# Queries among the value projections, and first scores ahead of the group weights, in a one-core token tower

## The diff under test

Each engine's list is reordered; the operations stay. The first four queries go into the last steps of the second loop and take the banks 0, 1, 2 and 7 that `mixed` leaves; their first two rounded copies go into ScalarE's loop. Two queries of the second sequence follow, then the transposes of the first group weights, then the scores of tile 0, which no longer wait for the group weights and need only the first two remainders. The last two queries stand behind those scores, ahead of the group product. On VectorE the second normalisation, the last two remainders and the factors of `alpha` move behind the product of tile 0.

```diff
@@ -299,7 +299,13 @@
 
         def gwT_bank(j):
 
-            return bank(j if j < GTS else 4 + j - GTS)
+            return bank(3 + j if j < GTS else 4 + j - GTS)
+
+        QUERY_BANK = [0, 1, 2, 7, 5, 6, 7, 5]
+
+        def query_bank(j):
+
+            return bank(QUERY_BANK[j])
 
         PER_PASS = 2
         FIRST_PASS = KT + 1
@@ -769,6 +775,24 @@
                 product(bank(5 + i % 2)[:, 0:W2N], lambda h, n: X1H[b][0:n, h, c], lambda h, n: X1L[b][0:n, h, c],
                         vAh, vAl, vB1, vB2).then_inc(m["pr_filled"], 1)
 
+            def query(j):
+                blk, c0 = divmod(j, 2)
+                w = slice(P, XC) if c0 else slice(0, P)
+                if j < QPS:
+                    pe.wait_ge(m["x1_ready"], NT - QPS + j + 1)
+                    pe.wait_ge(m["h_taken"], NT - QPS + j + 1)
+                elif j < QPS + 2:
+                    pe.wait_ge(m["pr_taken"], NT - 1 + j - QPS)
+                else:
+                    pe.wait_ge(m["qpl_taken"], (QPS, QPS + 1)[j - QPS - 2])
+                d = query_bank(j)
+                b, n = half_of(blk)
+                mm(d, kAh[:, w], X1H[b][:, 0, n], start=True, stop=False)
+                mm(d, kAl[:, w], X1H[b][:, 0, n], start=False, stop=False)
+                mm(d, kAh[:, w], X1L[b][:, 0, n], start=False, stop=False)
+                mm(d, kB1[:, w], X1H[b][:, 1, n], start=False, stop=False)
+                mm(d, kB2[:, w], X1L[b][0:DB + 2, 1, n], start=False, stop=True).then_inc(m["qp_filled"], 1)
+
             pe.wait_ge(m["xl_ones"], 1 + NB)
             for s in range(NT + 5):
                 if s < NT:
@@ -783,28 +807,17 @@
                     prepare("vB2", at["vA"] + 1)
                 if 5 <= s:
                     value_proj(s - 5)
-
-
-            def query(j):
-                blk, c0 = divmod(j, 2)
-                w = slice(P, XC) if c0 else slice(0, P)
-                if j >= 4:
-                    pe.wait_ge(m["qpl_taken"], j - 3)
-                elif j >= 1:
-                    pe.wait_ge(m["pr_taken"], min(NT, NT - 2 + j))
-                d = bank(4 + j % 4)
-                b, n = half_of(blk)
-                mm(d, kAh[:, w], X1H[b][:, 0, n], start=True, stop=False)
-                mm(d, kAl[:, w], X1H[b][:, 0, n], start=False, stop=False)
-                mm(d, kAh[:, w], X1L[b][:, 0, n], start=False, stop=False)
-                mm(d, kB1[:, w], X1H[b][:, 1, n], start=False, stop=False)
-                mm(d, kB2[:, w], X1L[b][0:DB + 2, 1, n], start=False, stop=True).then_inc(m["qp_filled"], 1)
+                if s > NT:
+                    query(s - NT - 1)
+
 
             def gw_T(j):
                 b, r = divmod(j, GTS)
                 pe.wait_ge(m["gw_ready"], b + 1)
                 if b:
-                    pe.wait_ge(m["qpl_taken"], 2 * QPS - 3 + r)
+                    pe.wait_ge(m["qpl_taken"], 2 * QPS)
+                else:
+                    pe.wait_ge(m["x1l_ready"], NT)
                 for q in range(4):
                     last = nc.tensor.transpose(gwT_bank(j)[:, q * P:(q + 1) * P], gw[:, 4 * j + q, :], ident[:])
                 last.then_inc(m["gwT_filled"], 1)
@@ -818,20 +831,19 @@
                     last = mm(d, gw[:, i, :], pr[:, i, 1:1 + D], start=(k == 0), stop=(k == KT - 1))
                 last.then_inc(m["u_filled"], 1)
 
-            for j in range(2 * QPS - 2):
+            for j in range(QPS, QPS + 2):
                 query(j)
             for j in range(GTS):
                 gw_T(j)
-            for j in range(2 * QPS - 2, 2 * QPS):
-                query(j)
 
             def scores(i, held):
                 b, k = divmod(i, KT)
                 n = slice(k * P, (k + 1) * P)
                 if k == 0:
-                    pe.wait_ge(m["qpl_taken"], QPS * (b + 1))
-                    pe.wait_ge(m["gwT_taken"], GTS * (b + 1))
+                    pe.wait_ge(m["qpl_taken"], QPS * b + 2)
                     pe.wait_ge(m["x1l_zeroed"], b + 1)
+                if k == KT // 2:
+                    pe.wait_ge(m["qpl_taken"], QPS * b + 4)
                 if i >= 1:
                     pe.wait_ge(m["s_copied"], i)
                 if held:
@@ -845,8 +857,15 @@
                     mm(d, qB[b][:, n], X1H[b][:, 1, c], start=False, stop=False)
                     last = mm(d, qB[b][:, n], X1L[b][:, 1, c], start=False, stop=True)
                 last.then_inc(m["s_filled"], 1)
+                if i == 0:
+                    for j in range(QPS + 2, 2 * QPS):
+                        query(j)
+                if k == 0:
+                    pe.wait_ge(m["gwT_taken"], GTS * (b + 1))
                 if i >= 1:
                     pe.wait_ge(m["z_ready"], i)
+                else:
+                    pe.wait_ge(m["qpl_taken"], 3)
                 if held:
                     pe.wait_ge(m["l_copied"], held[1] + 1)
                 for hf in range(2):
@@ -1236,7 +1255,7 @@
                 blk, c0 = divmod(j, 2)
                 act.wait_ge(m["qp_filled"], j + 1)
                 b, n = half_of(blk)
-                sc.copy((qB if c0 else qAh)[b][:, n], bank(4 + j % 4)).then_inc(m["qph_taken"], 1)
+                sc.copy((qB if c0 else qAh)[b][:, n], query_bank(j)).then_inc(m["qph_taken"], 1)
 
             def gw_hi(j):
                 act.wait_ge(m["gwT_filled"], j + 1)
@@ -1269,19 +1288,19 @@
                     i = s - 6
                     act.wait_ge(m["pr_filled"], i + 1)
                     sc.copy(pr[:, i, :], bank(5 + i % 2)[:, 0:W2N]).then_inc(m["pr_taken"], 1)
+                if s in (NT + 3, NT + 4):
+                    query_hi(s - NT - 3)
             act.wait_ge(m["pr_taken"], NT)
             gelu_groups(1)
             exp_groups(0)
-            sc.activation(aw[:, 1:2], aw[:, 0:1], ACT.Exp, scale=-1.0).then_inc(m["alpha_exp"], 1)
-            for j in range(QPS):
+            for j in range(2, QPS):
                 query_hi(j)
             exp_groups(1)
-            for j in range(QPS, 2 * QPS - 2):
+            sc.activation(aw[:, 1:2], aw[:, 0:1], ACT.Exp, scale=-1.0).then_inc(m["alpha_exp"], 1)
+            for j in range(QPS, QPS + 2):
                 query_hi(j)
             for j in range(GTS):
                 gw_hi(j)
-            for j in range(2 * QPS - 2, 2 * QPS):
-                query_hi(j)
 
             def phi_parts(s):
 
@@ -1360,6 +1379,9 @@
             for s in range(NT + 1):
                 if s < NT:
                     biased_scores(s)
+                if s == 0:
+                    for j in range(QPS + 2, 2 * QPS):
+                        query_hi(j)
                 if s == 1:
                     for j in range(GTS, NB * GTS):
                         gw_hi(j)
@@ -1663,10 +1685,10 @@
                 b, n = half_of(blk)
                 dve.wait_ge(m["qph_taken"], j + 1)
                 if c0:
-                    v.tensor_tensor(qB[b][DB:P, n], bank(4 + j % 4)[DB:P, :], f(qB[b][DB:P, n]), ALU.subtract
+                    v.tensor_tensor(qB[b][DB:P, n], query_bank(j)[DB:P, :], f(qB[b][DB:P, n]), ALU.subtract
                                     ).then_inc(m["qpl_taken"], 1)
                 else:
-                    v.tensor_tensor(qAl[b][:, n], bank(4 + j % 4), f(qAh[b][:, n]), ALU.subtract).then_inc(m["qpl_taken"], 1)
+                    v.tensor_tensor(qAl[b][:, n], query_bank(j), f(qAh[b][:, n]), ALU.subtract).then_inc(m["qpl_taken"], 1)
 
             def gw_lo(j):
                 b, c = half_of(j)
@@ -1675,23 +1697,25 @@
                 v.tensor_tensor(gL[b][:, c], d, f(gD[b][:, c]), ALU.subtract)
                 v.tensor_tensor(gP[b][DB:P, c], d[DB:P, :], f(gD[b][DB:P, c]), ALU.subtract).then_inc(m["gwT_taken"], 1)
 
-            norm_groups(0)
             for j in range(2):
                 q_lo(j)
             shift_groups(1)
-            for j in range(2, QPS):
-                q_lo(j)
-            norm_groups(1)
-            for j in range(QPS, 2 * QPS - 2):
+            norm_groups(0)
+            for j in range(2, QPS + 1):
                 q_lo(j)
             for j in range(GTS):
                 gw_lo(j)
-            for j in range(2 * QPS - 2, 2 * QPS):
-                q_lo(j)
-            dve.wait_ge(m["alpha_exp"], 1)
-            link(v.tensor_scalar(aw[:, 2:3], aw[:, 1:2], 1.0, None, ALU.add))
-            link(v.reciprocal(aw[:, 2:3], aw[:, 2:3]))
-            link(v.tensor_tensor(aw[:, 3:4], aw[:, 1:2], aw[:, 2:3], ALU.mult))
+            q_lo(QPS + 1)
+
+            def behind_first_scores():
+
+                norm_groups(1)
+                for j in range(QPS + 2, 2 * QPS):
+                    q_lo(j)
+                dve.wait_ge(m["alpha_exp"], 1)
+                link(v.tensor_scalar(aw[:, 2:3], aw[:, 1:2], 1.0, None, ALU.add))
+                link(v.reciprocal(aw[:, 2:3], aw[:, 2:3]))
+                link(v.tensor_tensor(aw[:, 3:4], aw[:, 1:2], aw[:, 2:3], ALU.mult))
 
             def u_take(b):
 
@@ -1809,6 +1833,8 @@
                     x2_lo(KT + 1)
```

(2 more changed lines are left out.)

## The computation

```python
def _L0_attn_ref(x, W_qkv, b_qkv, W_proj, b_proj, W_gp, alpha):
    qkv = x @ W_qkv + b_qkv
    q, k, v = jnp.split(qkv, 3, axis=-1)
    attn_scores = jnp.einsum('bnd,bmd->bnm', q, k) * scale
    gw = jax.nn.softmax(jax.nn.gelu(v @ W_gp, approximate=False), axis=-1)
    group_weight = jnp.einsum('bng,bmg->bnm', gw, gw)
    attn_scores = jax.nn.softmax(attn_scores * group_weight, axis=-1)
    a = jax.nn.sigmoid(alpha)
    attn_weights = (1.0 - a) * attn_scores + a * group_weight
    out = jnp.einsum('bnm,bmd->bnd', attn_weights, v)
    return out @ W_proj + b_proj
...
h = _L0_tok_ref(x, ...)
h = h + _L0_attn_ref(_layernorm(h), ...)
h = h + _L0_ffn_ref(_layernorm(h), ...)
```

## Baseline

| | before |
|---|---|
| time, median of 3 (lowest to highest) | 470.39 us (470.22 to 473.29) |
| profiled execution: its time, its span | 471.55 us, 469.7 us |
| busy: PE, PE weight loads | 436.5 us (93%), 360.1 us (77%) |
| busy: DVE, ACT, POOL | 297.6 (63%), 228.7 (49%), 145.8 us (31%) |
| chain that ended last | PE 67%, DMA 12%, DVE 12%, issue 3%, POOL 3%, ACT 2% |

### Profiler output for the unedited kernel

One profiled execution on the slowest core, in us unless ns is written; L12 is line 12 of the kernel. 1 busy time (PEld: TensorE's weight loads), 2 busy tenths in 40 slices (PEclk: granted clock), 3 DMA queues, 4 the chain that ended last, 5 costly groups with the idle time before them and its releaser, 6 DMA issues.

```text
span 469.7 us, 8294 instructions
## 1 busy us (share of the span) xinstructions
PE 436.5 (93%) x3086; PEld 360.1 (77%) x3086; DVE 297.6 (63%) x776; ACT 228.7 (49%) x415; POOL 145.8 (31%) x235
## 2 busy tenths in 40 slices
PE   5989998898698999999999989999999899999995
PEld 2667755697477888888888878889985576877895
DVE  6489872684935486667777586767765333543564
ACT  4568632598523535553432384887875321222220
POOL 5878500374100037220002393003451332212310
PEclk9999999999978999999999999999999999999999
DMA  3343000200000000500000000001809999999504
GB/s 95 109 133 99 5 2 0 102 1 29 1 1 0 1 0 1 201 3 0 1 0 1 1 2 0 1 1 39 365 20 420 391 367 374 372 377 387 170 18 134
DMA packets 14231, 49.64 MB, mean 106 GB/s; under 512 B 3504, under 2 KB 8528, under 8 KB 9968
## 3 DMA queue, kind: packets, MB, share of 16 engines
q1 hardware_dynamic: 7584, 43.21, 24.6%
q0 software_dynamic: 2912, 3.37, 2.6%
q10 hardware_dynamic: 3696, 2.54, 1.7%
HBM read 45.94 MB, written 3.15 MB: 104 GB/s over the span
## 4 chain that ended last, share of the span: by engine, by line
PE 67%; DMA 12%; DVE 12%; issue 3%; POOL 3%; ACT 2%; SPq 0%; POOLq 0%; ACTq 0%
DMA w1r<-in_p_w 10%; PE ps L888 10%; PE ps L934 8%; PE ps L1091 6%; PE ps L1032 3%; PE ps L870 3%; PE ps L1061 2%; PE ps L914 2%; PE ps L842 2%; DMA tok<-in_L_tok_wte,ints 2%; PE ps L915 2%; PE ps L918 2%; PE ps L916 2%; PE ps L917 2%; PE ps L843 2%
## 5 line engine op out<-in xcount | busy, mean ns | idle before, releaser
L888 PE MATMUL ps<-pr,et 128*128 128x192 f32 x256 | 48.1, 340 | 2.1 <-DVE et L1744 1.6
L888 PEld LDWEIGHTS ps<-pr,et 128*128 128x128 f32 x256 | 42.7, 194 | 5.4 <-ACT et L1313 3.1
L1091 PE MATMUL ps<-ys,ct 128*128 128x192 f32 x256 | 45.2, 330 | 1.1 <-DMA ys<-ys_dram 1.1
L1911 DVE TENSOR_TENSOR res<-ps,res 128x384 f32<-128x384 f32 x64 | 35.7, 558 | 14.6 <-PE ps L1091 10.1
L1091 PEld LDWEIGHTS ps<-ys,ct 128*128 128x128 f32 x256 | 41.2, 190 | 4.5 <-issue 2.7
L495 POOL TENSOR_SCALAR ve<-mv 128x1 f32<-128x1 f32 x32 | 12.1, 380 | 94.6 <-DVE mv L1759 53.3
L579 POOL DMA_DIRECT2D ys<-ys_dram x32 | 19.7, 619 | 69.4 <-DMA ys_dram<-ysb 67.8
L1302 ACT ACTIVATE scs<-ps,pr 128x1024 f32<-128x1024 f32 x16 | 17.9, 1116 | 37.8 <-PE ps L846 37.8
L1429 ACT ACTIVATE hs<-ps 128x384 f32<-128x384 f32 x16 | 7.9, 491 | 58.1 <-PE ps L1032 58.1
L1306 ACT ACTIVATE zz<-zz,nmx 128x1024 f32<-128x1024 f32 x16 | 18.4, 1152 | 27.3 <-DVE nmx L1738 27.0
L1902 DVE COPY ysb<-ps 128x192 f32<-128x192 f32 x16 | 5.7, 357 | 39.3 <-PE ps L1061 39.3
(11 more groups left out here) (318 smaller groups left out, 1202.4 us busy)
## 6 DMA issues: line engine op xcount, KB each, us to landing
w1r<-in_p_w SPq DMA_DIRECT2D x16, 1152.0 KB, 19.0
w2r<-in_p_w SPq DMA_DIRECT2D x16, 1152.0 KB, 18.6
ys_dram<-ysb ACTq DMA_DIRECT2D x16, 96.0 KB, 8.5
ys<-ys_dram POOLq DMA_DIRECT2D x32, 48.0 KB, 7.2
phT<-in_p_phi SPq DMA_DIRECT2D x1, 1024.0 KB, 4.7
wT<-in_p_qkv SPq DMA_DIRECT2D x1, 774.0 KB, 4.0
out<-res SPq DMA_DIRECT2D x3, 192.0 KB, 3.4
out<-res ACTq DMA_DIRECT2D x3, 192.0 KB, 3.8
```

The costliest lines, as they stand in the source:

```text
L888: last = mm(d[:, 0:D], et[:, k, :], pr[:, b * KT + k, 1:1 + D], start=(k == 0), stop=(k == KT - 1))
L1091: last = mm(bank(5 + q % 3)[:, h * D:(h + 1) * D], ct[:, u % 2, k + h, :], ys[:, t % YR, b, :], start=True, stop=True)
L1911: v.tensor_tensor(res[:, i:i + 2, :], bank(5 + q % 3)[:, 0:2 * D].rearrange("p (h d) -> p h d", h=2), res[:, i:i + 2, :], ALU.add).then_in ...
```

## Forecast, written ahead of the run

A VectorE chain was taken to bound the kernel ahead of the attention loop. The first turn's 5.8 us should reach the end, less some tenths for loads and about 2 us for one low-clock stretch: 465.0 us, range 463.0 to 468.0.

## On the chip

Run time went down by 1.3%.

The changed kernel takes 466.01 us (median of 4 runs, 464.32 to 466.28). The kernel before, run with it, takes 471.66 us (4 runs, 470.22 to 473.29). The ratio is 0.9872, with a 95% interval of 0.9824 to 0.9920. The profiled execution of the changed kernel took 464.32 us; its span is 462.5 us against 469.7.

A forecast was written before the change was run, and what follows sets the result against it.

The forecast's parts named there:

- The sum of the schedule: Start of attention loop: first scores at 122.5 instead of 129.70 us, column sums 133.0 instead of 138.82, first turn 141.2 instead of 147.04.
- The clock: TensorE before the change: first scores at 0.43 us a matmul against 0.23 in the next tile; lower-clock matmuls followed the 1.97 us gap.
- another such stretch: Behind the gaps of 1.3 us before the weight transposes or 1.7 us before the sums: lower-clock matmuls, costing about 2 us.
- late loads: Weight loads in the attention loop, released by TensorE's progress: they take some tenths off the 5.8 us gain.
- Queries among the value projections: Second loop: four queries of 1.16 us fill about 1.7 us of TensorE holes; second Gelu and table load end about 2 us later.
- The second normalisation behind the first tile: VectorE: this 1.85 us item no longer stands before the first scores; query remainders then end near 133.0 us.
- From the region to the end: Behind the first turn the loop is full on TensorE, so the 5.8 us should reach the end, less some tenths for loads.

## Afterwards

### Why the prediction was right, and which of its terms were not

**The cause.** The gain comes from starting the scores of the first attention tile ahead of most of VectorE's chain (query and group-weight remainders, second normalisation) instead of behind it. With that part of the change alone the kernel took 464.59 us, a ratio of 0.9843 to the kernel before, as good as the whole change (466.01 us, 0.9872). In the traces, the distance from a fixed transposition near 109 us to the second turn of the attention loop was 46.46 us before, 39.19 with the change and 39.11 with the early scores alone. About half of those 7.27 us is time won by the order, and about half a TensorE clock that no longer falls.

**The sum of the schedule: right.** Forecast were the first scores at 122.5, the first product at 128.3, the column sums at 133.0 and the first turn at 141.2 us; the trace has 122.28, 128.24, 132.82 and 141.14. The sums now wait for VectorE, whose last query remainder ends 1.7 us later than before (132.76 against 131.04). What went away is the 9.1 us (129.70 to 138.82) that TensorE needed behind that chain, for two tiles of scores and group products: these now run beside it.

**The clock: right in direction, wrong in place and size.** The prediction priced the first scores at the full clock, but read the low matmuls after the first turn as the effect of the 1.97 us wait ahead of that turn. It therefore left them out of the gain, and allowed for another such stretch, of about 2 us, behind the shorter waits of the changed kernel. Its sum leaves only 0.4 us for that stretch and for late loads together: 470.39 less 5.8 is 464.6, and the forecast is 465.0. The reading of the wait failed: the 1.97 us wait stayed, yet the product behind it took 2.87 instead of 4.42 us, 1.55 us that the forecast didn't have, and behind the waits of 1.30 and 1.57 us the clock was 1.00 too. In the kernel before, filling only the 4 us hole ahead of the first scores with matmuls brought both low stretches (0.50 in the first scores, 0.64 in the first product with the values) to 1.00, with the 1.97 us wait unchanged, and shortened the distance by 3.65 us, half of the change's 7.27. Extra matmuls in the three holes that the changed kernel still has moved the distance by 0.01 us: nothing was left to win there. So, in these executions, about half of the gain is the clock that the order keeps up, and the half that is left (3.62 us) the order itself. By the ratios of the runs the filled hole was worth 0.6% and the change 1.3%.

The Trainium skill's page "TensorE: Matmul & The Clock Gate", section "Wait — 56ns, not 53.3ns?", gives 426.7 ns from start to start for 512 columns at the lower level and 215.7 at the upper. The traces here have 0.43 us in the first scores of the kernel before, which agrees, and 0.23 us in those of the changed one, a little more; the measurement decides.

**Queries among the value projections: no gain.** The prediction counted 1.7 us of holes as room for them and 2 us of delay as their price. Both were there: the Gelu's table load came 2.0 us later. With this part alone the ratio was 0.9974 (0.9934 to 1.0013), and the distance fell by 0.6 us. The holes were not on the path: the first scores still waited for VectorE, whose last group remainder ended at 129.15 us.

**The second normalisation behind the first tile** isn't needed beside early scores either, as the run with early scores alone shows. What it is worth without early scores stays open. With only the first scores put back, they kept a clock of 1.00 and the distance was 41.14 us, so 5.3 of the 7.27 us were still won there. But part of that is a clock that didn't fall in the one execution profiled: with the queries alone moved it fell to 0.50, behind the same waits of 1.29 and 0.35 us and the same matmuls. And the whole kernel took 469.31 us, 3.3 above the changed one. About 1.4 us of that is not explained by the region; the profiled execution has a low-clock stretch near 275 us, and whether its other runs do stays open.

**From the region to the end: right.** The second turn came 7.45 us earlier and the span ended 7.2 us earlier; the two transfers of expert weights that the end waits for began 7.5 and 6.9 us earlier. The profiled execution, at 464.32 us, gained more than the median. The other three runs, 465.90 to 466.28 us at a granted clock of 0.994 to 0.995 against 0.998, would fit a low stretch of 1.7 us in the matmuls near 80 us, ahead of everything changed, which three of the other kernels' profiles show (5.77 against 4.09 us); no trace of those three runs was taken. So the closeness of the median to the forecast is in part luck: the region gave 7.27 us where the sum had 5.8, and three of the four runs lost 1.6 to 2.0 us against the profiled one, for a reason that no trace of them shows.

### What to carry to other kernels

When one engine waits for the last item of another's chain, look for its first work that needs only the first items, and move that ahead; it matters little that the chain itself then ends later (1.7 us here), as long as what stood behind it now runs beside it. Filling idle holes is worth nothing where they aren't on the path: here four queries put into them changed the time by less than the runs resolve. And where a hole on TensorE is followed by matmuls at half clock, separate the two shares by filling the hole with matmuls that nobody reads.

### What the runs showed of the hardware

A hole's price in clock was not confined to the matmuls just behind it: in the executions profiled, with the 4 us hole at 126 us filled, the stretch at 0.64 that began at 148.4 us, after 14 us at a mean of 0.97, was gone too. The length of the last wait doesn't tell: a 1.97 us wait was followed by 1.00 in the changed kernel and by 0.64 in the kernel before, and in the kernel with the queries alone moved the clock was already down (0.50) behind waits of 1.29 and 0.35 us. With the first scores put back, the same matmuls behind the same two waits kept 1.00. The same group of matmuls, behind the same 1.62 us wait near 80 us, took 4.09 us in four profiled executions and 5.77 us in three others, with nothing changed ahead of it. So a trace of one execution shows what the clock did there, and not what an edit does to it each time.
